# Layer 0's second sign-weight product: seven half-size products in place of eight, and layer 1's large weights loaded later

## The chip, the cores and the metric

One Trainium2 chip, all 8 cores. Each core computes one of the eight batch entries (4096 tokens x 1024) by itself, with the same program; there are no exchanges between cores. The metric is the device time of the slowest core, in microseconds. Weights are prepared on the host (transposed, cast to bf16); everything that depends on x runs on the chip.

## The reference

Two layers, each `x + attention(LN(x)) + ffn(LN(x))`. The change lies in layer 0's ffn, and the loads it moves are those of layer 1:

```python
# layer 0, ffn: weights replaced by their sign times the mean size of their row
alpha = mean(abs(w), axis=1);  bw = alpha * sign(w)
h   = gelu(einsum('bsd,hd->bsh', xn, bw1) + b1)      # 1024 -> 4096
out = einsum('bsh,dh->bsd', h, bw2) + b2             # 4096 -> 1024
# layer 1, attention: v = xn @ Wv.T, turned by exp(i t f), summed over t, turned back, @ Wo.T
# layer 1, ffn: logits = xn @ W_in.T + b_in; silu of the nodes on each tree's path; @ W_out.T
```

## The kernel before, in words

Three stages follow each other on every core: `stage_attn` (layer norm, the attention of layer 0 and the signs of w1), `stage_ffn` (layer 0's ffn, the sum with x and with the attention, and layer 1's layer norm) and `stage_fg` (all of layer 1). Within a stage each engine has its own program (`pe_prog`, `act_prog`, `dve_prog`, `pool_prog`, `sync_prog`), run in the order written; they meet at counting semaphores only. There is no planner: the order of work is the order of these loops.

`stage_ffn` cuts 4096 tokens into NCH = 8 chunks q of 512. For a chunk, `layer1(q)` makes 32 tiles (NTT) of the hidden layer: tile j is 8 matmuls of 128 x 512 with the signs of w1 as weights, into one of four PSUM banks `ph`; ScalarE's `gelu` (L1322) turns each into bf16, in `hC`. `layer2(q)` then takes the four rows s of 128 tokens (row i = 4q + s): the weights are 128 tokens of `hC`, the moving operand the signs of w2 (`sw2`, fp8, 32 slices j of 1024 columns), 32 matmuls of 512 columns for each of two column halves n, into `po[i % 2]` (L1285). The order is layer1(0), layer1(1), layer2(0), layer2(1), then layer1(q), layer2(q) for q from 2. Every product of hC and signs must still be scaled by alpha (`a2`).

Around it:
- GpSimd loads w2 in eight pieces into the four slots of `wst` (L1215). ScalarE makes signs of them (`sign2`, L1314), placed between the gelus of the first two chunks; VectorE sums their sizes (`size2`, L1384, L1386). TensorE adds those over the partitions with a matrix of ones (L1295) after row 0, and VectorE scales the result into `a2` (L1395).
- For each row VectorE multiplies the PSUM row by `a2` (L1465), adds it to `xo` (L1468), takes statistics (L1470 to L1473); ScalarE takes the root (L1328); VectorE normalises into `xnb` (`normalize`, L1402, L1406). SyncE stores both and loads the row four further on (L1146); GpSimd adds x to it by DMA (L1220).
- VectorE and ScalarE also make the tables of cos and sin for layer 1, in two parts of 2048 columns, in chunks 2 and 3.
- Layer 1's weights come by GpSimd's queue: wv after the signs (L1227), win in chunk 3 (L1233), wout when the last layer1 is done (L1240), wo when the last row is done (L1243). All tensors have fixed places in SBUF, and a load may start when what lies there is dead.

`stage_fg` starts with `v_tiles(0)` (64 matmuls, L1591) into four banks that ScalarE empties (L1678), then the logits (L1610), the tree's ancestors (L1621), and the output: `from_tree` (L1626, needs wout) and `from_memory` (L1633, needs wo). VectorE turns and sums the memory (`rotor`), with GpSimd's small operations for the carry (L1568 to L1574).

## Time and profile before

| | us |
|---|---|
| median of 3 runs | 2489.23 |
| fastest, slowest of the 3 | 2485.05, 2850.93 |
| span of the profiled execution, slowest core | 2485.8 |
| span of the other cores in it | 2472.4 to 2483.6 |
| TensorE busy | 2454.2 |
| VectorE, ScalarE, GpSimd busy | 1205.8, 742.3, 409.5 |

The page gives no other time for the profiled execution than its span; it lies 3.4 us under the median. The run of 2850.93 us stands alone. Busy time of TensorE counts overlapping matmuls once, so it says that matmuls were under way, and not at what rate.

### The profile page before, as it was taken

How to read it: one execution, taken by the hardware profiler on the slowest of the kernel's cores; microseconds unless marked ns; L12 is line 12 of the kernel's file. 1: busy time of each engine (PE TensorE's matmuls, PEld its weight loads, DVE VectorE, ACT ScalarE, POOL GpSimd, SP SyncE). 2: the span in 40 equal slices, each digit the busy share in tenths (PEclk: the TensorE clock that was granted, in tenths of full speed). 3: DMA queues.
4: the chain of work that ended last, by engine and by line, in shares of the span. 5: the costliest groups of instructions: out<-in, count | busy, mean ns of one | idle time of the engine just before them, and what ended most of it. 6: DMA issues, size and time to landing. Idle time of an engine off the chain costs nothing.

```text
span 2485.8 us, 33570 instructions; the slowest of 8 cores (2472.4 to 2485.8 us)
## 1 busy us (share of the span) xinstructions
PE 2454.2 (99%) x12292; PEld 1157.6 (47%) x12292; DVE 1205.8 (49%) x1440; ACT 742.3 (30%) x1108; POOL 409.5 (16%) x497
## 2 busy tenths in 40 slices
PE   8999998999999999999999999999999999999998
PEld 5554444444444444444444444444444444444443
DVE  5666656334456338233322112020478875577562
ACT  3455455333333137204242221304122112112210
POOL 1111111223357700000001000000111221121000
PEclk9999999999999999999999999999999999999999
DMA  8899769655556666452419132232822202212210
GB/s 221 196 214 211 177 186 269 192 189 192 187 190 209 186 143 120 91 140 50 121 26 186 47 89 77 60 89 47 168 62 80 85 21 66 85 40 57 74 68 34
DMA packets 128017, 307.32 MB, mean 124 GB/s; under 512 B 41712, under 2 KB 62576, under 8 KB 118640
## 3 DMA queue, kind: packets, MB, share of 16 engines
q1 hardware_dynamic: 89264, 189.30, 23.8%
q0 software_dynamic: 36288, 111.68, 21.7%
q10 hardware_dynamic: 2304, 4.20, 0.6%
q8 instruction: 101, 1.65, 0.3%
q14 instruction: 60, 0.49, 0.1%
HBM read 227.55 MB, written 109.05 MB: 135 GB/s over the span
## 4 chain that ended last, share of the span: by engine, by line
PE 92%; DMA 4%; DVE 1%; issue 1%; ACT 1%; POOL 0%; ACTq 0%; DVEq 0%; SPq 0%; POOLq 0%
PE ff_po L1285 18%; PE at_fe L594 17%; PE ff_ph L1267 17%; PE fg_ps L1610 9%; PE at_fe L558 7%; PE fg_po L1626 4%; PE fg_pm L1626 4%; PE fg_ps L1591 4%; PE at_fe L543 4%; DMA e_h<-at_est 2%; PE fg_pm L1633 2%; PE fg_po L1633 2%; PE fg_pm L1621 1%; DMA at_xt<-x 1%; DMA ff_wst<-w2T 1%
## 5 line engine op out<-in xcount | busy, mean ns | idle before, releaser
L594 PE MATMUL at_fe<-at_fT,at_aT 128*128 128x512 bf16 x2048 | 453.6, 380 | 0.0
L1267 PE MATMUL ff_ph<-ff_xc,ff_sw 128*128 128x512 bf16 x2048 | 443.3, 379 | 2.0 <-ACT ff_hC L1322 2.0
L1285 PE MATMUL ff_po<-ff_sw,ff_hC 128*128 128x512 fp8e4 x2048 | 443.3, 379 | 0.3 <-ACT ff_sw L1314 0.3
L1267 PEld LDWEIGHTS ff_ph<-ff_xc,ff_sw 128*128 128x128 fp8e4 x2048 | 200.3, 98 | 243.8 <-issue 2.6
L1285 PEld LDWEIGHTS ff_po<-ff_sw,ff_hC 128*128 128x128 bf16 x2048 | 200.3, 98 | 242.6 <-issue 1.4
L594 PEld LDWEIGHTS at_fe<-at_fT,at_aT 128*128 128x128 bf16 x2048 | 198.6, 98 | 233.2 <-issue 6.3
L1322 ACT ACTIVATE ff_hC<-ff_ph,ff_b,at_a 128x512 bf16<-128x512 f32 x256 | 198.1, 777 | 258.0 <-PE ff_ph L1267 257.8
L558 PE MATMUL at_fe<-at_fC 128*128 128x512 bf16 (+3 forms) x1152 | 236.8, 361 | 1.9 <-ACT at_fC L731 1.0
L1610 PE MATMUL fg_ps<-fg_xn,fg_win 128*128 128x512 bf16 x1024 | 230.2, 379 | 0.0
L1693 ACT ACTIVATE fg_acts<-fg_ps,fg_binc 128x512 bf16<-128x512 f32 x128 | 86.8, 686 | 444.0 <-DVE fg_dec L1774 437.7
L1465 DVE TENSOR_TENSOR ff_po<-ff_po,ff_a 128x1024 f32<-128x1024 f32 x32 | 39.4, 1232 | 253.0 <-PE ff_po L1285 252.9
L558 PEld LDWEIGHTS at_fe<-at_fC 128*128 128x128 bf16 x1152 | 108.6, 98 | 111.9 <-issue 3.8
L1610 PEld LDWEIGHTS fg_ps<-fg_xn,fg_win 128*128 128x128 bf16 x1024 | 100.2, 98 | 120.8
L1722 DVE TENSOR_TENSOR_SCAN fg_sums<-fg_ones,fg_carry,fg_prod 128x512 f32<-128x512 bf16 x128 | 153.9, 1262 | 1.6 <-POOL fg_carry L1574 1.6
L1220 POOL DMA_DIRECT2D ff_xo<-x x32 | 27.3, 918 | 722.2 <-DMA ff_xo<-x1p_h 722.2
L1402 DVE RECIPROCAL ff_st<-ff_st 128x1 f32<-128x1 f32 x32 | 5.2, 164 | 288.6 <-ACT ff_st L1328 288.6
L720 ACT ACTIVATE at_aT<-at_ein 128x2048 bf16<-128x2048 f32 x36 | 68.8, 1910 | 199.0 <-DVE at_ein L881 199.0
L1759 DVE SCALAR_TENSOR_TENSOR fg_msk<-fg_pm,fg_need,fg_acts 128x512 bf16<-128x512 f32 x128 | 90.1, 746 | 72.8 <-PE fg_pm L1621 68.7
L1568 POOL TENSOR_TENSOR fg_cprod<-fg_sums,fg_rot 128x2 f32<-128x2 f32 x28 | 53.8, 1920 | 422.0 <-DVE fg_sums L1722 422.0
L543 PE MATMUL at_fe<-at_xT,at_wn 128*128 128x512 bf16 x512 | 115.3, 386 | 4.9 <-ACT at_est L648 3.7
L1626 PE MATMUL fg_po<-fg_wout,fg_msk 128*128 128x512 bf16 x512 | 116.9, 382 | 1.4 <-DVE fg_msk L1759 1.2
L648 ACT COPY at_est<-at_fe 128x512 f32<-128x512 f32 (+2 forms) x144 | 77.2, 550 | 131.0 <-PE at_fe L558 94.1
(151 smaller groups left out, 2485.9 us busy)
## 6 DMA issues: line engine op xcount, KB each, us to landing
at_ein<-e_h SPq DMA_DIRECT2D x64, 1024.0 KB, 7.0
e_h<-at_est POOLq DMA_DIRECT2D x72, 512.0 KB, 10.0
at_xt<-x SPq DMA_DIRECT2D x32, 512.0 KB, 7.1
...
```

Source lines behind the costliest of these rows:

```text
L543: ins = tensor.matmul(bank(u), wn[:, o:o + 128], xT[:, k * 512:(k + 1) * 512], start=(k == 0), stop=(k == NKT - 1))
L558: ins = tensor.matmul(bank(u)[:, c:512], fC[:, a * 4096 + k * 512 + r * 128:a * 4096 + k * 512 + (r + 1) * 128], fC[:, q * 4096 + k * 512 ...
L594: ins = tensor.matmul(pfe[i % 2][:, n * 512:(n + 1) * 512], aT[s % 2][:, t * 2048 + b * 512 + r * 128:t * 2048 + b * 512 + (r + 1) * 128], ...
L1267: ins = tensor.matmul(ph[r % 4][:], sw1[:, o:o + 128], xc[:, (1 - q % 2) * 4096 + k * 512:(1 - q % 2) * 4096 + (k + 1) * 512], start=(k == ...
L1285: ins = tensor.matmul(po[i % 2][:, n * 512:(n + 1) * 512], hC(q)[:, j * 512 + s * 128:j * 512 + (s + 1) * 128], sw2[:, j * 1024 + n * 512: ...
L1322: scalar.activation(out=hC(q)[:, j * 512:(j + 1) * 512], in_=ph[r % 4][:], func=AF.Gelu, scale=a1[:, j:j + 1], bias=b1[:, j:j + 1]).then_i ...
L1591: ins = tensor.matmul(ps[k % 4][:], wv[:, c * 1024 + k * 128:c * 1024 + (k + 1) * 128], xn[:, x0 + c * 512:x0 + (c + 1) * 512], start=(c = ...
L1610: ins = tensor.matmul(ps[j % 4][:], win[:, c * 2048 + j * 128:c * 2048 + (j + 1) * 128], xn[:, x0 + c * 512:x0 + (c + 1) * 512], start=(c ...
L1626: tensor.matmul((po if s % 2 == 0 else pm)[:, n * 512:(n + 1) * 512], msk[:, j * 512 + s * 128:j * 512 + (s + 1) * 128], wout[:, j * 1024 ...
L1633: ins = tensor.matmul((po if s % 2 == 0 else pm)[:, n * 512:(n + 1) * 512], rr[:, r0 + k * 512 + s * 128:r0 + k * 512 + (s + 1) * 128], wo ...
L1722: vector.tensor_tensor_scan(out=dst[:, k * 512:(k + 1) * 512], data0=ones[:], data1=src[:, k * 512:(k + 1) * 512], initial=carry[:, col:co ...
L1759: vector.scalar_tensor_tensor(out=msk[:, j * 512:(j + 1) * 512], in0=pm[:, half * 512:(half + 1) * 512], scalar=need[:, half:half + 1], in ...
```

## The change

The second product, per unit u of 256 tokens (two rows, m = 0 or 1 within a chunk of 512), is written as a 2 x 2 product of blocks: A11 and A12 are the first 128 tokens with the first and second half of the 4096 hidden columns, A21 and A22 the second 128 tokens; B11, B12, B21, B22 are the quarters of the signs of w2 (hidden halves by output halves). Instead of eight block products there are seven (`product`, 16 matmuls of 512 columns each), in this order:

| product | of | needs first |
|---|---|---|
| P1 | A11, B11 | |
| P5 | S1 = A21 + A22, T1 = B12 - B11 | `sums` |
| P6 | S2 = S1 - A11, T2 = B22 - T1 | `head` |
| P2 | A12, B21 | |
| P7 | S3 = A11 - A21, T3 = B22 - B12 | bank of P1 copied |
| P4 | A22, T4 = B21 - T2 | bank of P6 read |
| P3 | S4 = A12 - S2, B22 | `s4`, P1 + P2 taken |

C11 = P1 + P2; with U2 = P1 + P6 and U4 = U2 + P5: C12 = U4 + P3, C21 = U2 + P7 + P4, C22 = U2 + P7 + P5. The sums T1, T2 (VectorE) and T3, T4 (GpSimd) are made once, in fp8; T3 takes the place of B12. The sums S are made per chunk and unit by VectorE in bf16, S3, S2 and S4 in the place of A21, A11 and A12. Even units use the banks `ph`, odd ones `po`. Each quarter C is scaled by `a2` and added to `xo` in operations of 512 columns.

Also: w2's pieces are loaded in the order 0, 4, 1, 5, 2, 6, 3, 7; the signs are placed at every 1.5 tiles in place of 1.75; rows are normalised one unit later, in pairs; all chunks from 2 on share one buffer of `xc`, the other holds the f32 quarters; the tables are made in four parts of 1024 columns in chunks 2 to 5; in layer 1, wv is loaded after the tables, win after the last layer1, wout in two halves after P7 and P3 of the last unit, wo behind it, and the second transposed load of xn1 after the last row. The semaphores of the loads of w1's signs are joined in fours.

The core of the diff:

```diff
-    at("wout", NTILE * 1024, BF16, 128 * K)
-    at("wo", NKT * 1024, BF16, 64 * K)
-    at("msk", NTILE * 512, BF16, 80 * K)
-    at("win", NKT * NTILE * 128, BF16, 32 * K)
-    at("wv", NKT * 1024, BF16, 96 * K)
-    at("cosu", NKT * 512, BF16, 112 * K)
-    at("sinu", NKT * 512, BF16, 120 * K)
+    at("wout", NTILE * 1024, BF16, 64 * K)
+    at("wo", NKT * 1024, BF16, 96 * K)
+    at("msk", NTILE * 512, BF16, 112 * K)
+    at("win", NKT * NTILE * 128, BF16, 128 * K)
+    at("wv", NKT * 1024, BF16, 48 * K)
+    at("cosu", NKT * 512, BF16, 32 * K)
+    at("sinu", NKT * 512, BF16, 40 * K)
...
+        def t3_sum(g):
+            _, b12, _, b22 = quarters(g)
+            gpsimd.wait_ge(act_s, 8 * (g + 1))
+            gpsimd.wait_ge(dve_t1, g + 1)
+            gpsimd.tensor_sub(out=b12, in0=b22, in1=b12, saturate=False).then_inc(gp_t, 1)
+        def t4_sum(g):
+            _, _, b21, _ = quarters(g)
+            gpsimd.wait_ge(act_s, max(8 * (g + 1), 28))
+            gpsimd.wait_ge(dve_2, 7)
+            gpsimd.wait_ge(dve_t2, g + 1)
+            gpsimd.tensor_sub(out=piece(t4, g), in0=b21, in1=piece(t2, g), saturate=False).then_inc(gp_t, 1)
         for i in range(4):
             add_x(i)
-        gpsimd.wait_ge(act_s, NTT)
-        gpsimd.wait_ge(dve_2, 8)
+        for g in range(3):
+            t3_sum(g)
+        for g in range(3):
+            t4_sum(g)
+        t3_sum(3)
+        t4_sum(3)
+        for i in range(4, 24):
+            add_x(i)
+        gpsimd.wait_ge(fg_act, 15)
         gpsimd.dma_start(out=fg_wv[:].rearrange("p (k n) -> p k n", k=NKT),
                          in_=d["d_WvT"].rearrange("(k p) n -> p k n", p=128)).then_inc(fg_sem["ld_wv"], 16)
-        for i in range(4, 16):
+        for i in range(24, NTT):
             add_x(i)
-        gpsimd.wait_ge(fg_act, 9)
+        gpsimd.wait_ge(pe_h, NTT * NCH)
         for g in range(4):
             gpsimd.dma_start(
                 out=fg_win[:].rearrange("p (k n) -> p k n", k=NKT)[:, :, g * 512:(g + 1) * 512],
                 in_=d["d_WinT"].rearrange("(k p) n -> p k n", p=128)[:, :, g * 512:(g + 1) * 512]).then_inc(fg_sem["ld_win%d" % g], 16)
-
-        for i in range(16, NTT):
-            add_x(i)
-        gpsimd.wait_ge(pe_h, NTT * NCH)
-        gpsimd.dma_start(out=fg_wout[:].rearrange("p (k n) -> p k n", k=NTILE),
-                         in_=d["d_WoutT"].rearrange("(k p) n -> p k n", p=128)).then_inc(fg_sem["ld_wout"], 16)
-        gpsimd.wait_ge(pe_o, NTT)
+        for half in range(2):
+            gpsimd.wait_ge(pe_o, _products(2 * NCH - 1, P3 if half else P7))
+            gpsimd.dma_start(out=fg_wout[:, half * 8192:(half + 1) * 8192].rearrange("p (k n) -> p k n", k=NTILE // 2),
+                             in_=d["d_WoutT"].rearrange("(k p) n -> p k n", p=128)[:, half * 8:half * 8 + 8, :]).then_inc(
+                                 fg_sem["ld_wout"], 16)
         gpsimd.dma_start(out=fg_wo[:].rearrange("p (k n) -> p k n", k=NKT),
                          in_=d["d_WoT"].rearrange("(k p) n -> p k n", p=128)).then_inc(fg_sem["ld_wo"], 16)
     bl.gpsimd(pool_prog)
...
+        def unit(u):
+            q, m = u // 2, u % 2
+            h = hC(q)
+            top, low = 2 * m * 128, (2 * m + 1) * 128
+            h_done = NTT * (max(q, 1) + 1)
+            def product(n, rows, signs):
+                for j in range(16):
+                    ins = tensor.matmul(bank(u, n), rows(j), signs(j), start=(j == 0), stop=(j == 15))
+                ins.then_inc(pe_o, 1)
+            if u == 0:
+                tensor.wait_ge(act_s, NTT)
+            elif u == 1:
+                tensor.wait_ge(at_dve_o, NTT)
+            else:
+                tensor.wait_ge(dve_o, 4 * (u - 1))
+            tensor.wait_ge(act_h, h_done - 3)
+            product(1, lambda j: h[:, j * 512 + top:j * 512 + top + 128], lambda j: sw2[:, j * 1024:j * 1024 + 512])
+            tensor.wait_ge(act_h, h_done)
+            tensor.wait_ge(dve_s, 8 * q + 7)
+            if u == 0:
+                tensor.wait_ge(dve_t1, 4)
+            elif u == 1:
+                tensor.wait_ge(dve_a2, 1)
+            product(3, lambda j: s1[:, j * 256 + m * 128:j * 256 + (m + 1) * 128], lambda j: t1[:, j * 512:(j + 1) * 512])
+            tensor.wait_ge(dve_s2, u + 1)
+            if u == 0:
+                tensor.wait_ge(dve_t2, 4)
+            product(2, lambda j: h[:, j * 512 + top:j * 512 + top + 128], lambda j: t2[:, j * 512:(j + 1) * 512])
+            product(4, lambda j: h[:, (16 + j) * 512 + top:(16 + j) * 512 + top + 128],
+                    lambda j: sw2[:, (16 + j) * 1024:(16 + j) * 1024 + 512])
+            tensor.wait_ge(dve_p1, u + 1)
+            tensor.wait_ge(dve_s, 8 * (q + 1))
+            if u == 0:
+                tensor.wait_ge(gp_t, 7)
+            product(1, lambda j: h[:, j * 512 + low:j * 512 + low + 128], lambda j: sw2[:, j * 1024 + 512:(j + 1) * 1024])
+            tensor.wait_ge(dve_u2, u + 1)
+            if u == 0:
+                tensor.wait_ge(gp_t, 8)
+            product(2, lambda j: h[:, (16 + j) * 512 + low:(16 + j) * 512 + low + 128], lambda j: t4[:, j * 512:(j + 1) * 512])
+            if u == 0:
+                tensor.wait_ge(dve_0, 2)
+                tensor.wait_ge(dve_2, 8)
+                tensor.wait_ge(at_dve_o, NTT)
+                for n in range(2):
+                    ins = tensor.matmul(po[1][:, n * 512:(n + 1) * 512], ones[:], sum2[:, n * 512:(n + 1) * 512], start=True, stop=True)
+                ins.then_inc(pe_a, 1)
+            tensor.wait_ge(dve_s4, u + 1)
+            tensor.wait_ge(dve_c11, u + 1)
+            product(4, lambda j: h[:, (16 + j) * 512 + top:(16 + j) * 512 + top + 128],
+                    lambda j: sw2[:, (16 + j) * 1024 + 512:(17 + j) * 1024])
         def layer2(q):
...
+            for n in range(NTT):
+                if r == 8 + 3 * n // 2:
...
+        def t1_sum(g):
+            b11, b12, _, _ = quarters(g)
+            vector.wait_ge(act_s, max(8 * (g + 1), 20))
+            vector.tensor_sub(out=piece(t1, g), in0=b12, in1=b11, saturate=False).then_inc(dve_t1, 1)
+        def t2_sum(g):
+            _, _, _, b22 = quarters(g)
+            vector.wait_ge(act_s, max(8 * (g + 1), 24))
+            vector.wait_ge(dve_t1, g + 1)
+            vector.tensor_sub(out=piece(t2, g), in0=b22, in1=piece(t1, g), saturate=False).then_inc(dve_t2, 1)
+        def halves(q):
+            return hC(q)[:].rearrange("p (j m s c) -> p j m s c", j=NTT, m=2, s=2)
+        def sums(q):
+            h = halves(q)
+            if q:
+                vector.wait_ge(pe_o, _products(2 * q - 1, P5))
+                vector.wait_ge(dve_s2, 2 * q)
+            else:
+                vector.wait_ge(act_s, NTT)
+                vector.wait_ge(dve_2, 8)
+            s1v = s1[:].rearrange("p (j m c) -> p j m c", j=16, m=2)
+            for g in range(4):
+                vector.wait_ge(act_h, NTT * q + 20 + 4 * g)
+                a11, a21, a22 = h[:, 4 * g:4 * g + 4, :, 0, :], h[:, 4 * g:4 * g + 4, :, 1, :], h[:, 16 + 4 * g:20 + 4 * g, :, 1, :]
+                vector.tensor_add(out=s1v[:, 4 * g:4 * g + 4, :, :], in0=a21, in1=a22).then_inc(dve_s, 1)
+                vector.wait_ge(dve_s, 8 * q + 2 * g + 1)
+                vector.tensor_sub(out=a21, in0=a11, in1=a21).then_inc(dve_s, 1)
+        n_c = 0
+        def chain(ins):
+            nonlocal n_c
+            n_c += 1
+            ins.then_inc(dve_c, 1)
+        def head(u):
+            q, m = u // 2, u % 2
+            vector.wait_ge(pe_o, _products(u, P1))
+            if u:
+                vector.wait_ge(dve_o, 4 * u)
+            vector.tensor_copy(out=p1s[:], in_=bank(u, 1)).then_inc(dve_p1, 1)
+            a11 = halves(q)[:, 0:16, m, 0, :]
+            vector.wait_ge(dve_s, 8 * (q + 1))
+            vector.tensor_sub(out=a11, in0=s1[:].rearrange("p (j m c) -> p j m c", j=16, m=2)[:, :, m, :], in1=a11).then_inc(dve_s2, 1)
+        def mid(u):
+            vector.wait_ge(pe_o, _products(u, P6))
+            vector.wait_ge(dve_p1, u + 1)
+            vector.tensor_add(out=u2s[:], in0=bank(u, 2), in1=p1s[:]).then_inc(dve_u2, 1)
+            vector.wait_ge(dve_u2, u + 1)
+            chain(vector.tensor_add(out=u4s[:], in0=bank(u, 3), in1=u2s[:]))
+        def s4(u):
+            q, m = u // 2, u % 2
+            vector.wait_ge(pe_o, _products(u, P2))
+            vector.wait_ge(dve_s2, u + 1)
+            a12 = halves(q)[:, 16:32, m, 0, :]
+            vector.tensor_sub(out=a12, in0=a12, in1=halves(q)[:, 0:16, m, 0, :]).then_inc(dve_s4, 1)
+            vector.tensor_add(out=p1s[:], in0=bank(u, 4), in1=p1s[:]).then_inc(dve_c11, 1)
+        def x_at(i, n):
+            return xo[:, (i % 4) * D + n * 512:(i % 4) * D + (n + 1) * 512]
+        def add_row(i, n, c):
+            chain(vector.tensor_mul(out=c, in0=c, in1=a2[:, n * 512:(n + 1) * 512]))
+            vector.wait_ge(ld_a[i % 4], 16 * (i // 4 + 1))
+            vector.wait_ge(dve_c, n_c)
+            vector.tensor_add(out=x_at(i, n), in0=c, in1=x_at(i, n)).then_inc(dve_o, 1)
+        def c11(u):
+            vector.wait_ge(dve_c11, u + 1)
+            vector.wait_ge(dve_a2, 1)
+            add_row(2 * u, 0, p1s[:])
+        def late(u):
+            vector.wait_ge(pe_o, _products(u, P7))
+            vector.wait_ge(dve_c, n_c)
+            chain(vector.tensor_add(out=u2s[:], in0=bank(u, 1), in1=u2s[:]))
+            vector.wait_ge(dve_c, n_c)
+            chain(vector.tensor_add(out=c22s[:], in0=bank(u, 3), in1=u2s[:]))
+        def rest(u):
+            vector.wait_ge(dve_a2, 1)
+            vector.wait_ge(dve_c, n_c)
+            add_row(2 * u + 1, 1, c22s[:])
+            vector.wait_ge(pe_o, _products(u, P4))
+            chain(vector.tensor_add(out=u2s[:], in0=bank(u, 2), in1=u2s[:]))
+            vector.wait_ge(dve_c, n_c)
+            add_row(2 * u + 1, 0, u2s[:])
+            vector.wait_ge(pe_o, _products(u, P3))
+            chain(vector.tensor_add(out=u4s[:], in0=bank(u, 4), in1=u4s[:]))
+            vector.wait_ge(dve_c, n_c)
+            add_row(2 * u, 1, u4s[:])
+            vector.wait_ge(dve_o, 4 * (u + 1))
...
+        for k in range(6):
+            size2(k)
+        for g in range(3):
+            t1_sum(g)
+        for g in range(3):
+            t2_sum(g)
+        for k in (6, 7):
+            size2(k)
+        t1_sum(3)
+        t2_sum(3)
+        sums(0)
+        for u in range(2 * NCH):
+            q = u // 2
+            if u % 2 == 0 and 2 <= q <= 5:
+                table(q - 2)
+                if q == 5:
+                    table_ends()
+            if u % 2 == 0 and q >= 2:
+                sums(q)
+            head(u)
+            if u == 1:
+                sums(1)
+            elif u and u % 2 == 0:
+                normalize(2 * u - 2)
+                normalize(2 * u - 1)
+            mid(u)
+            if u % 2 == 1:
+                normalize(2 * u - 2)
+                normalize(2 * u - 1)
+            s4(u)
+            if u:
+                c11(u)
+            late(u)
+            if u == 0:
+                vector.wait_ge(pe_a, 1)
+                vector.wait_ge(dve_2, 8)
+                for n in range(2):
+                    ins = vector.tensor_scalar(out=a2[:, n * 512:(n + 1) * 512], in0=po[1][:, n * 512:(n + 1) * 512],
+                                               scalar1=1.0 / T, scalar2=None, op0=ALU.mult)
+                ins.then_inc(dve_a2, 1)
+                c11(u)
+            rest(u)
+        normalize(NTT - 2)
+        normalize(NTT - 1)
```

## Rows read from the trace of the kernel before

**Rows 1.** The page, busy time and share of the span; x instructions.

```profile
PE 2454.2 (99%) x12292; PEld 1157.6 (47%) x12292; DVE 1205.8 (49%) x1440; ACT 742.3 (30%) x1108; POOL 409.5 (16%) x497
```

**Rows 2.** The page, costliest groups: busy us, mean ns | idle before.

```profile
L1285 PE MATMUL ff_po<-ff_sw,ff_hC 128*128 128x512 fp8e4 x2048 | 443.3, 379 | 0.3 <-ACT ff_sw L1314 0.3
```

**Rows 3.** The chain that ended last, 880 to 1900: start, us, what.

```profile
1730.02 55.25 PE ff_po L1285 x256
1785.27 13.87 PE fg_ps L1591 x64
...
1844.03 6.91 PE fg_po L1626 x32
```

**Rows 4.** Timeline, last row of the stage: start, us, what [idle before].

```profile
1785.11 14.03 PE L1591 MATMUL fg_ps<-fg_xn,fg_wv 128*128 128x512 bf16 x64
1785.38 1.23 DVE L1465 TENSOR_TENSOR ff_po<-ff_po,ff_a 128x1024 f32<-128x1024 f32 x1 [7.91 <-PE ff_po L1285]
...
1786.72 1.23 DVE L1468 TENSOR_TENSOR ff_xo<-ff_po,ff_xo 128x1024 f32<-128x1024 f32 x1
...
1788.05 0.69 DVE L1470 BATCH_NORM_STATS2 ff_st<-ff_xo 128x6 f32<-128x512 f32 x1
1788.66 0.68 DVE L1471 BATCH_NORM_STATS2 ff_st<-ff_xo 128x6 f32<-128x512 f32 x1
...
1789.73 0.29 ACT L1328 ACTIVATE ff_st<-ff_st,ff_epsc 128x1 f32<-128x1 f32 x1 [13.51 <-DVE ff_st L1473]
...
1791.34 2.05 ACT L1678 CAST fg_vv<-fg_ps 128x512 bf16<-128x512 f32 x4
```

**Rows 5.** VectorE's groups by line and shape, whole span.

```profile
L1406 DVE TENSOR_SCALAR ff_xnb<-ff_xo,ff_st 128x1024 bf16<-128x1024 f32 x32 | 26.0, 812 | 5.6 <-DVE ff_st L1402 5.1
...
L1707 DVE TENSOR_TENSOR fg_prod<-fg_vv,fg_cosu 128x1024 bf16<-128x1024 bf16 x32 | 21.9, 683 | 2.1 <-ACT fg_vv L1678 1.2
```

**Rows 6.** Timeline, first layer2: a size sum, the last sign, row 0.

```profile
970.04 7.22 DVE L1384 TENSOR_REDUCE ff_a<-ff_wst 128x1024 f32<-128x4096 bf16 x1
...
1008.56 1.04 ACT L1314 ACTIVATE ff_sw<-ff_wst 128x1024 fp8e4<-128x1024 bf16 x1
...
1009.85 13.97 PE L1285 MATMUL ff_po<-ff_sw,ff_hC 128*128 128x512 fp8e4 x64 [0.35 <-ACT ff_sw L1314]
1023.66 1.88 PE L1295 MATMUL ff_ph<-ff_sum,ff_ones 128*128 128x512 f32 x4
...
1026.07 1.29 DVE L1395 TENSOR_SCALAR ff_a<-ff_ph 128x512 f32<-128x512 f32 x2 [38.82 <-PE ff_ph L1295]
```

**Rows 7.** One line of the attention stage: ns min/median/max.

```profile
L881 DVE TENSOR_TENSOR at_ein<-at_ein,at_mrow x36: 2277/2288/4215, 414.9 to 829.6; 128x2048 f32<-128x2048 f32 x36
```

**Rows 8.** Timeline of VectorE and GpSimd in the attention stage.

```profile
744.03 6.41 DVE L881 TENSOR_TENSOR at_ein<-at_ein,at_mrow 128x2048 f32<-128x2048 f32 x2
...
744.61 3.69 POOL L385 TENSOR_TENSOR at_zp<-at_aT 128x1024 f32<-128x1024 bf16 x1
748.44 3.13 POOL L389 TENSOR_TENSOR at_zc<-at_zp 128x512 f32<-128x512 f32 x1
751.72 2.12 POOL L385 TENSOR_TENSOR at_zp<-at_aT 128x1024 f32<-128x1024 bf16 x1
753.98 1.26 POOL L391 TENSOR_TENSOR at_zp<-at_zp 128x512 f32<-128x512 f32 x1
```

**Rows 9.** Timeline of TensorE, start of the span.

```profile
20.66 15.47 PE L543 MATMUL at_fe<-at_xT,at_wn 128*128 128x512 bf16 x64 [1.05 <-DVE at_xT L799]
...
44.80 13.98 PE L543 MATMUL at_fe<-at_xT,at_wn 128*128 128x512 bf16 x64
```

**Rows 10.** Busy us (x) by engine in three stretches, clock, DMA share, GB/s.

```profile
20.00:25.00 5.00, 4.34 (x14) 1.70 (x15) 0.60 (x2) 0.69 (x1) 0.00 (x0) 0.63 1.02 220
1800.00:1818.00 18.00, 18.00 (x86) 8.16 (x84) 12.11 (x17) 5.28 (x8) 2.12 (x6) 1.00 0.98 229
1818.00:1844.00 26.00, 26.00 (x122) 11.79 (x121) 22.97 (x27) 8.80 (x14) 2.96 (x7) 1.00 0.00 1
```

More of the change, by code:

```diff
@@ L1071, in place_fg, with _products @@
     ctx.fg, ctx.fg_sem = t, sems
+W2_ORDER = (0, 4, 1, 5, 2, 6, 3, 7)
+P1, P5, P6, P2, P7, P4, P3 = range(1, 8)
+def _products(u, which):
+    return 7 * u + which
 def stage_ffn(ctx, x_dram, xn_dram, x1p_dram, s1_dram, x1_dram, xn1_dram):
@@ L1248, in layer1 @@
         def layer1(q):
[L1249 removed]
+            tensor.wait_ge(ld_xc[q == 1], 16 * (q if q >= 2 else 1))
             for j in range(NTT):
@@ L1526, in sync_prog @@
         d = ctx.t
-        last = NTT - 1
-        sync.wait_ge(ff["dve_n"], NTT)
-        sync.dma_start(out=xn1_dram[last * 128:(last + 1) * 128, :], in_=ff["xnb"][:, 3 * D:4 * D]).then_inc(ff["st_n"][3], 16)
+        for b in range(4):
+            sync.wait_ge(ff["st_n"][b], 16 * 2)
+        sync.wait_ge(ff["dve_o"], 4 * 2 * NCH)
+        load_xn(sync, 1)
         for i in range(4):
```

261 lines of the change are left out of this document (116 added, 145 removed).

## The prediction, made before the changed kernel ran

> **What bounds the kernel now.** I read the page's head first: TensorE is busy for 99% of the 2485.8 us span, no other engine for more than half [rows 1]. The table of groups then gives the part that changes, the second sign layer: 2048 matmuls of 512 columns [rows 2]. The duration there (379 ns) overlaps the next matmul, so the rate is read from the chain that ended last: 55.25 us for 256 of them, 0.2158 us each, and the next stage's matmuls start where the last one ends [rows 3]. TensorE goes through all 16 half chunks of this stage without waiting for VectorE. So every matmul removed is time gained, unless something that hid behind it now ends last; and what is to be costed is where TensorE waits. VectorE's duty in one row of output (128 tokens) is two operations on 1024 columns, two half statistics and an aggregate, then ScalarE's root, all behind a row of matmuls of 13.8 us [rows 4].
>
> **Matmuls removed.** A unit of 256 tokens took 2 rows x 2 column halves x 32 = 128 matmuls; now it takes 7 products x 16 = 112. For 16 units: 256 fewer, 256 x 0.2158 = 55.3 us. Shapes and types are those of before (bf16 weights, fp8 moving), so I keep the rate. One product lasts 16 x 0.2158 = 3.45 us, a unit 24.2 us.
>
> **VectorE per unit.** Prices: normalising a row takes 0.81 us, a bf16 operation of two inputs on 1024 columns 0.68 [rows 5]. Two operations on 512 f32 columns from PSUM take 1.29 together [rows 6]; statistics on 512 are 0.69 and the next starts 0.61 later [rows 4], so 512 columns cost 0.69, and an independent follower overlaps by 0.08, where a dependent one starts 0.10 after the end (1785.38 + 1.23, then 1786.72). In f32, 1024 more columns cost 1.06 us (2.29 for 2048 [rows 7] against 1.23); in bf16 half of that, so 2048 columns take 1.22. A unit then has 16 operations on 512 columns (11.0), the two sums S2 and S4 (2.4), statistics (3.2), two rows normalised (2.2) and some fifteen dependences (1.5): 20.4 us of 24.2. It fits, with 4 us to spare. The first-order question is thus not load but order.
>
> **Odd units.** The unit before ends with P3, and only then can its last quarter be added, scaled, added to x, and the statistics of two rows taken: 0.27 us after the boundary (as the eviction in [rows 4]) start three operations (2.3 us), statistics of two rows follow (3.1 us), and at 5.7 us comes head: copy P1, form S2, ready at 7.5 us. TensorE needs S2 after P1 and P5, at 6.91, and starts 0.25 us after its release, as it did behind the last sign [rows 6]. That is 7.75 - 6.91 = 0.85 us of waiting. There are seven such units, 3 to 15 odd: 6.0 us. Even units from 4 on follow a first sign layer of 55 us; their head is free at P1's end and S2 is ready at 5.6 us: nothing. The cover there is VectorE's idle time, and without it they would pay the same 0.85 us.
>
> **Unit 1** pays more. In unit 0 the column sums of |w2| go through TensorE after P4 (1.9 us, as before [rows 6]) and VectorE cannot scale any quarter until it has them: it starts 0.5 us behind them, 2.9 us before unit 1 begins, and then has 1.3 (a2) + 1.6 + 1.6 + 2.4 + 2.4 (the four quarters) + 3.1 (statistics) + 1.8 (copy, S2), which ends at 11.3; 11.6 - 6.91 = 4.7 us. Unit 2 has the sums of chunk 1 (5.6 us) in unit 1 ahead of it; its own wait comes to 1.3 us.
>
> **Getting T1 to T4 ready** is the step with most in it. VectorE ends the sixth of its eight size sums at 969.9, and each costs 7.2 us for the reduction and 1.2 for the add [rows 4, 6]. The last sign ends at 1009.6, behind tile 62 of 64; tiles take 1.73 us, and the signs now end behind tile 54, the 24th behind tile 42: 995.8 and 975. VectorE must fit in four T1, four T2 and the S sums of chunk 0 before P5 of unit 0. No row shows an fp8 operation of two inputs on VectorE. It lies between 1.22 (the bf16 rate) and 2.29 us (2048 f32 [rows 7]); I take 2.29, as no row has a packed rate for anything but 16-bit data. The Trainium skill (VectorE: DVE Perf Modes, What auto-detection actually checks) has two elements per cycle for two inputs only if every tensor is 16-bit, which would mean 2.29 too; at 1.22 this part would be some 8 us shorter.
>
> GpSimd has eight such operations, T3 and T4. The nearest row is 2.12 us for 1024 results, so 4.2 us for 2048 [rows 8]. By itself that is hidden: 34 us, and T3 is wanted 13.8 us into unit 0. But VectorE and GpSimd exclude each other here: at 744 VectorE has two operations of 2.29 us to do and takes 6.41 us (one of the 36 took 4.2), while GpSimd's 2.12 us operation takes 3.69 and its 1.26 us operation 3.13 [rows 7, 8]. Each waits for the whole operation of the other. The walk, with GpSimd entering wherever VectorE pauses for a dependence:
> VectorE T1(0,1) to 974.5; GpSimd T3(0) to 978.7; T1(2), T2(0..2) to 987.7; T3(1), T3(2) beside the size sum, whose add waits until 996.2 and ends 997.4; T4(0), T4(1) beside the last size sum to 1006; add and T1(3) to 1009.5; T4(2) to 1013.7; T2(3) and the first S sum to 1016.7; T3(3) to 1020.9; two S operations to 1022.2; T4(3) to 1026.4; the rest of the S sums that P5 needs to 1029.2. P5 could have started at 1013.0: 16.4 us. Without the exclusion the same list ends at 1011.3 and costs nothing.
>
> With so long a pause TensorE's clock is at stake. In the first 25 us of the span, after short work and pauses, 64 matmuls took 15.47 us where the same later took 13.98 [rows 9]; the granted clock over their first 5 us was 0.63 of full, a mixture of 1.2 and 2.4 GHz, and 1.00 in every later stretch that I read [rows 10]. That is 1.5 us for one return; after a pause this long I put 2.1 us.
>
> **Moved loads.** The weight of the tree's logits (4 MB) is issued from GpSimd's queue behind the last adds of x, some 16 us into unit 14: 33 us before the next stage, which wants it 14 us in, and 18 us at 229 GB/s. The output weight's first half starts 7 us before the stage. The output weight's second half and Wo follow P3: 4 MB against 2 MB before. The queues were busy until 1818 and then stood still until the first use at 1844.0 [rows 3, 10]: 26 us of cover; 2 MB more at 229 GB/s plus a transposing load need about 9 + 9 us. Hidden, with 8 us left; without cover it would cost what is beyond that. xc has a single buffer, whose load has some 40 us. The tables are four in place of two and lie in VectorE's idle time under the first layer.
>
> **Border to the next stage.** ScalarE's first copy of the V tiles came at 1791.34 and ended 0.1 us before TensorE wanted the bank (1785.11 + 6.93) [rows 4]. It follows the root of the last row, which now comes 1.2 us later (three operations and two rows of statistics in place of two and one): 1.2 us.
>
> **Sum.** -55.3 + 16.4 + 2.1 + 4.7 + 1.3 + 6.0 + 1.2 = -23.6 us: profile 2485.8 to 2462.2. Of the runs shown the median is 2489.2, 3.4 us above the profiled span; I take the same offset: 2465.6.
>
> **Rivals.** (a) *No exclusion on this path*: GpSimd gets its turns without delaying VectorE. For: the rows show it for f32 operations alone. Against: its cause there does not look like one of type.  -55.3 + 13.2 = -42: 2447.
> (b) *Sums cost more than bf16 rows say*: S sums read and write pieces of 128 columns, the row 1024 contiguous. If they run at 2.29 for 2048, odd units pay 1.9 instead of 0.85 (+7.4), unit 1 and 2 some 3 more, the S sums of chunk 0 4.3 more: +15, 2480. Against: nothing shows a stride to matter.
> (c) *GpSimd slow on fp8*, the one that can end above 2489: at 8.4 us each, all eight operations outlast VectorE's own work and the walk ends at 1055, not 1029; from there each further microsecond per operation adds over 6 us. The gain is gone at 8.2 us each, and at 10 us the time is 2500. Against: bf16 and f32 inputs cost nearly the same per result (2.12 for 1024, 1.26 for 512 [rows 8]), so type seems not to matter. The Trainium skill (GPSIMD Engine Reference, Elementwise — side-by-side cycle accounting) has 4.5 us for 2048 f32; with it the sum would be 2 us higher.
> (d) *VectorE is never late*: statistics overlap better than I think, and only (a)'s small terms remain in part: below 2439.
>
> **How the numbers follow.** Forecast 0.50; (a) 0.20; (b) 0.15; (c) 0.07; (d) 0.05; anything else 0.03. The range 2441 to 2488 takes in the forecast, (a) and (b) and the bounds of the unknown terms (VectorE fp8 1.22 to 2.29, the wait of P5 0 to 35 us), and leaves out about 0.15. A difference of 2% (50 us) is about what a measurement of this kernel can tell from none. Faster by that needs nearly the whole 55.3 us: 0.05, case (d). Slower by that needs over 15 us per GpSimd operation: 0.02. The rest, 0.93, is within 2%.
>
> **What would show it.** 1792 second-layer matmuls in place of 2048 at 0.216 us. TensorE waiting for a VectorE S sum once, before the second product of unit 0, for some 16 us, with GpSimd's and VectorE's T operations stretched to 4 to 7 us around it; if both are unstretched, (a). Seven waits for S2 of 0.85 us, one of 4.7, one of 1.3; if 1.9, (b) and S2 rows of 2.3 us. GpSimd operations over 8 us with no VectorE operation beside them: (c). A wait for the output weights at the first tree product would break the step on the loads.

## The result, and the profile after

The changed kernel takes 2475.92 us (median of 5 runs), the kernel before 2491.66 (5 runs beside it). The ratio is 0.9951, interval 0.9937 to 0.9964: 9 to 16 us less, where 23.6 were forecast. The direction was right, the size about twice too large. Runs in which one die ran at a lower clock than the other are left out of this ratio, and of all ratios and times that follow.

The profiled execution took 2470.64 us, its slowest core 2469.1. The page's head answers to [rows 1]: 256 matmuls fewer, 54.2 us less TensorE work, but the span is only 16.7 us shorter: TensorE stands still for 69.1 us in place of 31.6.

```profile
PE 2400.0 (97%) x12036; PEld 1129.9 (46%) x12036; DVE 1419.1 (57%) x1756; ACT 747.7 (30%) x1118; POOL 448.4 (18%) x506
```

What TensorE waited for in the kernel after (engine, line, releaser: us in total, times, longest):

```profile
PE ff_ph L1327 <- DVE ff_s L1506: 18.8, 1, 18.8
PE fg_ps L1803 <- DMA fg_xn<-xn_h: 9.8, 1, 9.8
PE ff_po L1327 <- DVE ff_hC L1525: 7.6, 8, 3.6
...
PE fg_ps L1803 <- ACT fg_vv L1890: 1.4, 1, 1.4
```

The first, third and fourth stand in the prediction with about these sizes. The second does not: TensorE waits for the second transposing load of the next stage, and it does so on all eight cores: 9.5 to 11.6 us on seven of them and 19.1 us on core 1, where the weights of the next stage take some 10 us longer to land than on the others. What holds them back there is not shown.

Cut at the border of the stages, the two profiles say the same. From the first matmul of the ffn stage to the first V tile the kernel before took 888.4 us (896.72 to 1785.11, core 6), the kernel after 864.95 (892.62 to 1757.57, core 2): 23.4 less, where the terms of that stage sum to 24.8. From there to the end: 700.7 before, 711.5 after, 10.8 more, where 1.2 was forecast. (The remaining 4.1 us of the 16.7 lie ahead of the stage. They belong to the choice of the core: its first matmul starts between 885.6 and 896.7 over the eight cores before, between 887.2 and 893.1 after.)

TensorE in unit 0 and in unit 1 (timeline: start, us, what [idle before]):

```profile
1005.64 3.62 PE L1327 MATMUL ff_ph<-ff_sw,ff_hC 128*128 128x512 fp8e4 x16
1028.09 5.45 PE L1327 MATMUL ff_ph<-ff_t,ff_s 128*128 128x512 fp8e4 x16 [18.83 <-DVE ff_s L1506]
1033.37 3.62 PE L1327 MATMUL ff_ph<-ff_t,ff_hC 128*128 128x512 fp8e4 x16
...
1063.00 5.06 PE L1327 MATMUL ff_po<-ff_t,ff_hC 128*128 128x512 fp8e4 x16 [3.57 <-DVE ff_hC L1525]
```

The wait ahead of P5 is there, and the product behind it takes 5.45 us in place of 3.62. The granted clock shows why (busy us by engine in a stretch, clock, DMA share, GB/s): a mixture of 1.2 and 2.4 GHz after the pause, then full speed.

```profile
1028.00:1034.00 6.00, 5.91 (x19) 2.32 (x20) 2.37 (x3) 0.00 (x0) 0.00 (x0) 0.68 0.01 3
1034.00:1040.00 6.00, 6.00 (x29) 2.74 (x28) 1.38 (x2) 0.00 (x0) 0.00 (x0) 1.00 0.00 0
```

VectorE and GpSimd ahead of that wait, from two timelines:

```profile
1007.68 5.91 DVE L1481 TENSOR_TENSOR ff_t<-ff_sw 128x2048 fp8e4<-128x2048 fp8e4 x1
1013.70 2.29 DVE L1487 TENSOR_TENSOR ff_t<-ff_sw,ff_t 128x2048 fp8e4<-128x2048 fp8e4 x1
1015.90 4.31 DVE L1506 TENSOR_TENSOR ff_s<-ff_hC 128x1024 bf16<-128x1024 bf16 x1
1020.32 4.12 DVE L1508 TENSOR_TENSOR ff_hC<-ff_hC 128x1024 bf16<-128x1024 bf16 x1
1024.37 0.68 DVE L1506 TENSOR_TENSOR ff_s<-ff_hC 128x1024 bf16<-128x1024 bf16 x1
```

```profile
999.05 12.39 POOL L1262 TENSOR_TENSOR ff_t<-ff_sw,ff_t 128x2048 fp8e4<-128x2048 fp8e4 x3 [13.00 <-DVE ff_sum L1476]
1013.74 5.93 POOL L1255 TENSOR_TENSOR ff_sw<-ff_sw 128x2048 fp8e4<-128x2048 fp8e4 x1 [2.29 <-DVE ff_t L1481]
1019.63 4.26 POOL L1262 TENSOR_TENSOR ff_t<-ff_sw,ff_t 128x2048 fp8e4<-128x2048 fp8e4 x1
```

An S operation takes 0.68 us alone and 4.31 when it meets GpSimd's T3(3), 4.12 when it meets T4(3). That is a whole GpSimd operation each time. The Trainium skill (SBUF — State Buffer, SBUF: two separate sides) has the pair of ports that the two engines share as an exclusive lock for the whole instruction, also against a VectorE operation with two inputs in SBUF. The trace agrees.

At the border, TensorE and SyncE's queue:

```profile
1803.19 0.60 PE L1833 MATMUL fg_pm<-fg_dec,fg_paths 128*128 128x512 bf16 x2
1813.56 5.25 PE L1803 MATMUL fg_ps<-fg_xn,fg_wv 128*128 128x512 bf16 x16 [9.78 <-DMA fg_xn<-xn_h]
```

```profile
1766.46 42.24 SPq L1730 DMA_TRANSPOSE fg_xn<-xn_h  x1
```

The transposing load holds its queue for 42.24 us. Of the eight transposing loads the quickest lands 9.0 us after its issue, the median one 9.6. Before, the same load was issued at 1748.94, ahead of the big weights (1761.2, 1786.1), and held the queue for 6.16. In the diff it has moved: the sync program of the next stage issues it, once its buffer is free of the f32 quarters of the new product, which lie in the same place. GpSimd's queue shows what is ahead of it now, and a stretch of the load's time (columns as above) shows the 16 DMA engines busy throughout, with a share of 1.07:

```profile
1724.23 3.57 POOL L1281 DMA_DIRECT2D fg_win<-WinT  x4 [0.21 <-issue]
1751.44 0.88 POOL L1286 DMA_DIRECT2D fg_wout<-WoutT  x1 [23.65 <-PE ff_po L1327]
1758.45 0.87 POOL L1286 DMA_DIRECT2D fg_wout<-WoutT  x1 [6.14 <-PE ff_po L1327]
1759.38 0.87 POOL L1289 DMA_DIRECT2D fg_wo<-WoT  x1
```

```profile
1766.00:1790.00 24.00, 23.93 (x111) 10.87 (x112) 17.69 (x22) 9.01 (x15) 3.38 (x6) 1.00 1.07 202
```

Wo landed 52.2 us after its issue, at 1811.6, the transposing load at 1813.3. So 10 MB of weights took 87 us, from 1724.2 to 1811.6: 8.7 us for one MB, not the 4.5 of the prediction.

### The profile page after: what moved, and what is told of

Read it like the earlier page. It is cut to its first block, busy times and chain, and to the rows that moved or that the text cites. A ratio compares the mean times of both kernels' runs of the same rounds, so it can differ in the third digit from the quotient of the medians.

```text
span 2469.1 us, 33952 instructions; the slowest of 8 cores (2459.4 to 2469.1 us)
## 1 busy us (share of the span) xinstructions
PE 2400.0 (97%) x12036; PEld 1129.9 (46%) x12036; DVE 1419.1 (57%) x1756; ACT 747.7 (30%) x1118; POOL 448.4 (18%) x506
## 4 chain that ended last, share of the span: by engine, by line
PE 84%; DMA 6%; DVE 6%; issue 3%; ACT 1%; POOL 0%; DVEq 0%; SPq 0%; ACTq 0%; POOLq 0%
PE at_fe L594 17%; PE ff_ph L1313 15%; PE fg_ps L1822 8%; PE ff_ph L1327 7%; PE at_fe L558 7%; PE ff_po L1327 6%; PE fg_po L1838 4%; PE fg_pm L1838 4%; PE at_fe L543 4%; PE fg_ps L1803 4%; DMA e_h<-at_est 2%; PE fg_pm L1845 2%; PE fg_po L1845 2%; DMA fg_xn<-xn_h 2%; PE fg_pm L1833 1%
## 5 line engine op out<-in xcount | busy, mean ns | idle before, releaser
L1506 DVE TENSOR_TENSOR ff_s<-ff_hC 128x1024 bf16<-128x1024 bf16 x32 | 25.7, 804 | 226.3 <-ACT ff_hC L1410 226.1
L1803 PE MATMUL fg_ps<-fg_xn,fg_wv 128*128 128x512 bf16 x512 | 114.8, 383 | 11.2 <-DMA fg_xn<-xn_h 9.8
L1838 PE MATMUL fg_pm<-fg_wout,fg_msk 128*128 128x512 bf16 x512 | 115.6, 379 | 0.0
L1327 PE MATMUL ff_po<-ff_sw,ff_hC 128*128 128x512 fp8e4 x512 | 114.4, 379 | 0.0
```

The costliest lines, as they stand in the source:

```text
L1327: ins = tensor.matmul(bank(u, n), rows(j), signs(j), start=(j == 0), stop=(j == 15))
L1803: ins = tensor.matmul(ps[k % 4][:], wv[:, c * 1024 + k * 128:c * 1024 + (k + 1) * 128], xn[:, x0 + c * 512:x0 + (c + 1) * 512], start=(c = ...
L1838: tensor.matmul((po if s % 2 == 0 else pm)[:, n * 512:(n + 1) * 512], msk[:, j * 512 + s * 128:j * 512 + (s + 1) * 128], wout[:, j * 1024 ...
```

## Experiments

Each kernel is compared with the kernel before on the same chip, and the figure in brackets is the 95% interval of the ratio. Theory: two causes stand behind the loss. GpSimd's last operations hold VectorE ahead of P5, as forecast, and the transposing load comes late behind the moved weight loads, which was not forecast. Rivals stand in each expectation.

**1. GpSimd waits until the first S2 sum is done.** Hold back three of its T operations:

```diff
-        for g in range(3):
+        for g in range(2):
             t4_sum(g)
+        gpsimd.wait_ge(dve_s2, 1)
+        t4_sum(2)
         t3_sum(3)
```

> The last three T operations of GpSimd (T4 of group 2, T3 and T4 of group 3) wait until S2 of unit 0 is formed; nothing else changes. Exclusion theory: VectorE's list no longer has them in between, so P5 of unit 0 starts about 8 us after P1's end in place of 18.8; the three operations (12.7 us) then lie under P6, P2 and P7, and P7 or P4 wait 2 to 3 us for them. Net 7 to 8 us less waiting in unit 0, 2 us less at half clock: ratio to before about 0.991. Rival (VectorE's own list, with fp8 at one element per cycle, is what is late): P5 still waits 18 us, and P7 waits for GpSimd on top, ratio 0.996 to 0.998.

Measured: 0.9896 [0.987, 0.9923], from two runs of 2458.37 and 2462.05 us.

```profile
1018.00 6.39 PE L1329 MATMUL ff_ph<-ff_t,ff_s 128*128 128x512 fp8e4 x16 [6.62 <-DVE ff_s L1508]
```

```profile
1020.61 3.83 POOL L1262 TENSOR_TENSOR ff_t<-ff_sw,ff_t 128x2048 fp8e4<-128x2048 fp8e4 x1 [13.34 <-DVE ff_hC L1527]
1024.39 3.83 POOL L1255 TENSOR_TENSOR ff_sw<-ff_sw 128x2048 fp8e4<-128x2048 fp8e4 x1
```

The wait of P5 falls from 18.8 to 6.6 us, the S operations take 0.69 us, and a GpSimd operation that meets no VectorE operation takes 3.83 us. The exclusion is the cause of most of that wait. P7 and P4, which need T3 and T4, wait for nothing, where 2 to 3 us were expected.

**2. GpSimd computes a sixteenth of each T3 and T4 piece.** The rest of T4 is zero, the rest of T3 is the sign block as it was; the products keep their size.

```diff
-            gpsimd.tensor_sub(out=b12, in0=b22, in1=b12, saturate=False).then_inc(gp_t, 1)
+            gpsimd.tensor_sub(out=b12[:, :, 0:32], in0=b22[:, :, 0:32], in1=b12[:, :, 0:32], saturate=False).then_inc(gp_t, 1)
```

(and the same for T4, after a memset of T4.)

> GpSimd's eight T operations work on 128 of 2048 columns each (T3 and T4 are left out but for a sixteenth), with one fill of T4's place by GpSimd. VectorE's work is untouched. Exclusion theory: VectorE's T1 and T2 operations all take 2.3 us and the S sums 0.7; P5 of unit 0 waits 0 to 2 us in place of 18.8, and no clock is lost there: 19 to 21 us less, ratio about 0.987. Rival (VectorE's own list is late): P5 still waits 15 us or more, ratio 0.994 to 0.995.

Measured: 0.9868 [0.9852, 0.9885].

```profile
995.64 3.62 PE L1332 MATMUL ff_ph<-ff_sw,ff_hC 128*128 128x512 fp8e4 x16
999.10 3.62 PE L1332 MATMUL ff_ph<-ff_t,ff_s 128*128 128x512 fp8e4 x16
```

```profile
PE fg_ps L1808 <- DMA fg_xn<-xn_h: 21.7, 1, 21.7
```

P5 follows P1 at once. VectorE's own list was thus never the bound. The 21.7 us are those of the slowest core alone. Its first MB of the logits' weight landed 22.7 us after its issue, on the other seven cores 13.1 to 16.6 us, and these wait 7.7 to 10.8 us, no longer than in the changed kernel: an earlier end of the stage does not lengthen the wait, since the weights are issued behind work of this stage and move with it. One such late core stands in several of the profiles, as core 1 did in that of the changed kernel.

**3. The second half of the output weight, and with it Wo, waits for the transposing load** (the memset of the carries goes ahead of it):

```diff
             gpsimd.wait_ge(pe_o, _products(2 * NCH - 1, P3 if half else P7))
+            if half:
+                gpsimd.wait_ge(fg_sem["ld_xn1"], 16)
```

> GpSimd issues the second half of the output weights and Wo only when the second transposed load of xn1 has landed (the carry's memset goes ahead of the wait). Theory that these 4 MB (as bf16) crowd the transposed load: it lands 10 to 15 us after its issue in place of 46.9, the wait of 9.8 us before the V tiles of chunk 1 and 1.8 us at lower clock are gone; the output weights come later and may cost 0 to 5 us at the first tree product. Ratio about 0.991 to 0.993. Rival (the load is slow by itself at this place, from the stores and its late issue): it still takes over 40 us, the wait stays, and the weights make a second wait of 20 us or more: ratio above 1.000.

Measured: 0.9906 [0.9889, 0.9923], 11 us less than the changed kernel (by the two intervals 6 to 17). There is no wait for the transposing load on any core and none for the output weight; three cores wait 0.6 to 1.5 us for Wo, and one waits 3.9 us for masks. The load landed 20.4 us after its issue, later than the 10 to 15 expected.

```profile
1767.40 16.83 SPq L1733 DMA_TRANSPOSE fg_xn<-xn_h  x1
```

This prices the unforecast wait: 0.0045 of 2484 is 11 us, and the profile has 9.8 for the wait and 1.6 for the clock behind it.

**4. Statistics of a pair of rows behind the next unit's S2 sum** (`stats(u - 1)` after `head(u)` for unit 2 and the odd units; without a diff, since it only moves calls).

> Where units follow each other directly (units 1, 2 and the odd ones), the statistics of the two rows just made (3.1 us on VectorE) come after the next unit's P1 copy and S2 in place of before. Theory that S2 is late by VectorE's order alone: the seven waits of 0.58 us for S2 vanish, that of unit 1 falls from 3.6 to about 0.5 and with it 1.4 us at lower clock: 7 to 9 us less in all, ratio about 0.992. Rival (S2 waits for the semaphore of P1, the copy or the port): the waits stay, ratio 0.995. The statistics themselves still fit in the unit, so nothing new should wait; if VectorE is fuller than I read it, the wait moves to S4 before P3.

Measured: 2464.28 and 2468.67 us, ratio about 0.993, without an interval, so the time alone does not settle it. Its profile tells more:

```profile
1057.26 3.61 PE L1327 MATMUL ff_po<-ff_t,ff_hC 128*128 128x512 fp8e4 x16 [0.55 <-DVE ff_hC L1525]
```

```profile
PE ff_po L1327 <- DVE ff_hC L1525: 0.5, 1, 0.5
PE ff_ph L1327 <- DVE ff_hC L1525: 0.4, 1, 0.4
```

Nine waits of 8.2 us in all become two of 0.9 (and one of 0.2), and the product in unit 1 keeps the full clock, worth 1.4 more: some 8.5 us by the profile, about 5 by the ratio. The order of VectorE's list, not its load, was the bound there.

**5 and 6. The kernel before, with the loads at the border placed as in the changed one, all but the weight of the logits; and with the transposing load alone moved.** Eight products, everything else as before. Both have this edit, and in 5 the output weight also goes in two halves behind rows 30 and 31:

```diff
-                if i == 4 * (NCH - 1):
-                    sync.wait_ge(pe_h, NTT * NCH)
-                    load_xn1(1)
...
+        for b in range(4):
+            sync.wait_ge(ff["st_n"][b], 16 * 2)
+        load_xn(sync, 1)
```

> The kernel before, with its eight products, and only the loads at the border placed as in the changed kernel: the second transposing load is issued behind the store of the last row (about 1792) in place of 1748.9, the tree's output weight goes in two halves behind the last row but one and the last row, and Wo behind it. Nothing is left out. Theory (a transposing load crawls while casting loads run): it takes about 42 us and lands about 1839, while TensorE wants it 46 us after the first V tile, about 1831: a wait of about 8 us and 1.6 us at the lower clock, ratio about 1.004. Rival (the loads are a sum of bytes, and the 10 us in the changed kernel come from seven products or from the earlier arrival): it lands within 25 us, no wait, ratio 1.000.

> The kernel before with the second transposing load alone issued behind the last row's store; the output weight and Wo stay where they were (issued about 1761 and 1786). Nothing is left out. Theory: it shares the queues with the rest of one weight and with Wo, so it takes 20 to 35 us and still lands before 1831: no wait, ratio 1.000. Rival (its place alone, and not the loads beside it, makes the wait): it takes over 40 us, a wait of some 8 us, ratio about 1.004.

Measured: 1.0001 [0.9989, 1.0014] and 0.9997 [0.9987, 1.0008]. For 5 the theory missed, which wanted a wait of 8 us: there is none.

```profile
1792.57 32.40 SPq L1520 DMA_TRANSPOSE fg_xn<-xn_h  x1
```

```profile
1785.35 17.64 SPq L1518 DMA_TRANSPOSE fg_xn<-xn_h  x1
```

The landings gave the better form. In 5 Wo landed at 1824.3 and the transposing load at 1827.4; in 6 at 1801.7 and 1805.0; in the changed kernel at 1811.6 and 1813.3; in experiment 3, where the first half is the last ahead of it, at 1782.8 and 1787.8. It lands 1.7 to 5.0 us behind the last weight load that was issued before it (0.9 to 5.0 over the slowest cores of the changed kernel and all twelve experiments). What counts is then the whole backlog, and in 5 the weight of the logits (4 MB) was not in it.

**9. The same with the weight of the logits in the backlog**, issued behind the last add of x:

```diff
         gpsimd.wait_ge(fg_act, 9)
-        for g in range(4):
-            gpsimd.dma_start(
...
         for i in range(16, NTT):
             add_x(i)
         gpsimd.wait_ge(pe_h, NTT * NCH)
+        for g in range(4):
+            gpsimd.dma_start(
...
         for half in range(2):
             gpsimd.wait_ge(pe_o, NTT - 1 + half)
```

> The kernel before, as in the run with the loads at the border moved, and with the 4 MB weight of the logits loaded late too: behind the last add of x (about 1761), then the output weight's halves and Wo. Nothing is left out. Theory (the transposing load lands 2 to 5 us behind the last of the weight loads that were issued before it; 10 MB of weights took 87 us in the changed kernel): Wo lands about 1849, the transposing load about 1851, TensorE wants it about 1831: a wait of 18 to 22 us, then matmuls at the lower clock, ratio 1.007 to 1.009. Rival (the wait in the changed kernel comes from the seven products, not from the loads): no wait, ratio 1.000.

Measured: 1.004 [1.0024, 1.0055]; Wo landed at 1841.2, the transposing load at 1842.9.

```profile
1843.15 6.52 PE L1593 MATMUL fg_ps<-fg_xn,fg_wv 128*128 128x512 bf16 x16 [9.87 <-DMA fg_xn<-xn_h]
```

The same wait, 9.2 to 10.9 us on all cores, in a kernel with no seven products in it. The theory's mechanism held and its size did not: 10 MB took 81.7 us, not 87, and TensorE asked at 1833.3, not 1831. The moved loads alone make this kernel slower, by 10 us (6 to 14 by the interval).

**10. Wo alone held back** (`wait_ge(ld_xn1, 16)` behind both halves):

> The changed kernel with Wo alone held until the transposing load has landed; the output weight's second half stays in front of it. Nothing is left out. Theory (queue of weight loads ahead of it): the transposing load lands 2 to 5 us behind that half, which now comes at about 1790: 26 to 29 us after its issue, before 1803.6, no wait, ratio 0.991 as with both held. Rival (any weight load beside it slows it at a rate of its own): over 37 us, a wait that remains, ratio over 0.993.

Measured: 0.9967 [0.9953, 0.998]. The transposing load landed 33.1 us after its issue, at 1800.0, 2.7 behind the second half (1797.3), and TensorE no longer waits for it; yet the kernel is no faster than the changed one. The wait moved:

```profile
PE fg_pm L1833 <- DVE fg_msk L1971: 12.2, 3, 11.1
```

```profile
1800.95 0.87 POOL L1291 DMA_DIRECT2D fg_wo<-WoT  x1 [41.27 <-issue]
1801.84 0.20 POOL L1778 TENSOR_TENSOR fg_cprod<-fg_sums,fg_rot 128x2 f32<-128x2 f32 x1
```

```profile
1803.13 2.46 DVE L1934 TENSOR_TENSOR_SCAN fg_sums<-fg_ones,fg_carry,fg_prod 128x512 f32<-128x512 bf16 x2 [13.16 <-POOL fg_carry L1784]
```

The experiment's own wait did it. GpSimd stood at it from 1759.7 until 1800.9, behind it were the carries that VectorE's scan needs, behind the scan the masks, and behind these TensorE. Of the expectation, the place behind the half and the missing wait for the load came true; the half was 7 us later than expected (1797.3 for 1790), and the time missed.

**7. Another order of the T operations.** VectorE takes its first T sums before and between its last two size sums; GpSimd, after one T4, waits for VectorE's first S2 before its other four operations; the column sums of |w2| go ahead of P4. GpSimd's part:

```diff
-        for g in range(3):
-            t4_sum(g)
-        t3_sum(3)
-        t4_sum(3)
+        t4_sum(0)
+        gpsimd.wait_ge(dve_s2, 1)
+        t3_sum(3)
+        for g in range(1, 4):
+            t4_sum(g)
```

> The changed kernel with another order of the T operations: VectorE takes T1 and T2 of the early groups between its size sums 6 and 7; GpSimd, after T3(0 to 2) and one T4, waits for VectorE's first two S operations before its other four; the column sums of |w2| go ahead of P4. Nothing is left out. Theory (the mutual exclusion with GpSimd near the end is what delays the S sums): the wait before the second product of unit 0 falls from 18.8 us to under 2, S sums take 0.69 us again, a wait of up to 5 us turns up before P7 or P4; net 14 us less, ratio about 0.989. Rival (the same GpSimd operations delay something else by as much): ratio 0.994 or more.

Measured: 0.988 [0.984, 0.992].

```profile
PE fg_ps L1806 <- DMA fg_xn<-xn_h: 21.0, 1, 21.0
...
PE ff_ph L1328 <- POOL ff_t L1262: 3.0, 1, 3.0
```

P5 starts at once, P4 waits 3.0 us, and its matmuls take 1.7 us longer behind that. The wait of unit 1 falls too, from 3.6 to 0.6 us, which it does in neither 1 nor 2; so this kernel already has part of what 4 gains. The 21.0 us are again those of one late core, the slowest; the other seven wait 7.6 to 10.2 us.

**8. The edits of 3, 4 and 7 together.**

> The changed kernel with three edits together: the T order of the run before, the statistics of a row pair behind the next unit's S2 sum, and the second half of the output weight and Wo held until the transposing load has landed. Nothing is left out. If the three causes are separate, their gains add: about 14 + 7 + 10 us against the changed kernel, no wait over 5 us on TensorE between the second sign layer and the tree, ratio about 0.982. Rival (one wait hides another, as an earlier end meets a later load): 0.987 or more.

Measured: 2435.72 us, 0.9811 [0.9791, 0.983], 35 us under the changed kernel (1.4%) and 1.9% under the kernel before. The gains of 7 (18 us), 3 (11) and 4 (5 to 8.5, partly in 7 already) sum to about as much, so the causes add up as far as the intervals can tell. The core that ended last waits 6.3 us for masks, as in experiment 10: it is a late core, whose transposing load landed 36.6 us after its first V tile, where on the others it was 27 to 32.

**11. As 8, but Wo alone held:**

> The changed kernel with the T order, the later statistics and Wo alone held (in place of both loads). Nothing is left out. The earlier the layer ends, the less of the 87 us of weight loads is done: the output weight's second half lands some 62 us after the first weight was issued (1691), about 1755 to 1762, the transposing load at about 1762, wanted about 1770: no wait, ratio 0.981 as with both held, and no wait for Wo. Rival: the earlier end brings the wait back, over 3 us, ratio over 0.983.

Measured: 0.9842 [0.9817, 0.9867]. Neither side had it: there is no wait for the transposing load, but 8 to 13 us for masks on every core, as in 10. This expectation was written before the result of 10 was known.

**12. As 8, with both loads behind GpSimd's first group of carries:**

```diff
+                if n == 0:
+                    gpsimd.wait_ge(ld_xn[1], 16)
+                    gpsimd.dma_start(out=wout[:, 8192:16384].rearrange("p (k n) -> p k n", k=NTILE // 2),
...
+                    gpsimd.dma_start(out=wo[:].rearrange("p (k n) -> p k n", k=NKT),
```

> As the run with all three edits, but the output weight's second half and Wo stand behind GpSimd's first group of carry operations of the next stage, so that the wait for the transposing load no longer holds them. Nothing is left out. Theory (that wait held the carries, VectorE's scans and TensorE for 6.3 us on the core that ended last, none on most cores): waits of TensorE for masks fall to 1.2 us on every core, the ratio to 0.979 to 0.980. Rival (the masks were late for another reason): the wait of 2 to 6 us stays on one or two cores, ratio 0.981 or more.

Measured: 0.9823 [0.9804, 0.9842]. The waits for masks are 1.2 us at most on every core, as forecast, but the time is not to be told from that of 8, and the ratio is not the 0.979 to 0.980 expected. The profile does not test the theory either: it has no late core (the load landed at most 30 us after the first V tile), and at such landings the cores of 8 waited no more than 0.3 us longer than those of 12. Six cores wait at most 1.0 us for Wo, two 1.4 and 1.8.

## Why the prediction was off, step by step

**Moved loads: this step failed.** It said "Hidden, with 8 us left"; it cost 9.8 us of waiting and 1.6 of clock, 11 us by experiment 3 and 10 by experiment 9. Two things were wrong in it.
The price: "2 MB more at 229 GB/s" took the rate of a stretch [rows 10] for that of landed weights. The program keeps layer 1's weights as f32 in memory and GpSimd's loads cast them on the way (the text ahead of the prediction has them as bf16 from the host; that is a mistake), and the KB of the page are those written. Rows of the kernel before would have told, of the output weight and, from the chain of [rows 3], of the second chunk's first V tile:

```profile
L1240 POOL DMA_DIRECT2D fg_wout<-WoutT x1: 1297/1297/1297, 1761.2 to 1761.2; - x1
...
DMA to landing us min/median/max: 38.6/38.6/38.6
```

```profile
1829.79 3.45 PE fg_ps L1591 x16
```

4 MB in 38.6 us are 9.6 us for one MB, half the rate.
The deadline: the 26 us of cover were counted up to the first tree product at 1844, which wants the output weight. The transposing load is wanted by the V tiles of the next chunk, at 1829.8 in the kernel before: 44.5 us after the first V tile and 14 us ahead of 1844. And it had moved behind the weights. By the prediction's own times the weights are issued from 33 us before the stage, and with the border's wait the load is wanted 46 us into it: 79 us, where 10 MB at 9.6 us each take 96. That is a wait of 17 us for a load that ends behind all the weights ahead of it; that it does so is what experiments 3, 5, 6, 9 and 10 added, and no row of the kernel before shows it.

**Matmuls removed**: 256 fewer, 1792 at the old rate. Right.

**The wait of P5**: 18.8 us for 16.4 (15.3 to 18.9 over the cores), the stretched operations of 4 to 6 us where the walk had them, its cause shown by 1 and 2. Rival (a) is out. So is (d): ten waits for VectorE stayed. The fp8 operations take 2.29 us on VectorE as forecast, 3.83 on GpSimd for 4.2 forecast; rival (c) is out.

**S2 waits**: 3.6 us in unit 1 for 4.7, 0.6 in unit 2 for 1.3, 0.57 in each of seven odd units for 0.85: 8.2 for 12.0. Part of that is a matter of counting. An idle time in a row starts at the end of the last matmul, which overlaps the next by 0.17 us (3.62 us in the row, 3.45 by the rate), so each pause delays TensorE by 0.17 more than it says. An odd unit is then delayed by 0.73 us for 0.85 forecast, and the walk came out almost step by step: in unit 15 S2 is ready 7.5 us after the boundary, as forecast, and P6 starts 0.14 us later, not 0.25. Rival (b) is out: S2 takes 1.22 us.

**Clock**: 1.8 us behind P5's wait for 2.1, but the return was counted once. It came again behind unit 1's wait (1.4) and at the border (1.6).

**Border**: 1.4 for 1.2.

The forecast's sum with the measured terms: -55.3 + 18.8 + 1.8 + 3.6 + 1.4 + 0.6 + 4.0 + 1.4 + 9.8 + 1.6 = -12.3, and the ratio gives -12.2. Of the 11.3 us between it and the forecast, 11.4 are the moved loads; the rest cancels. That the sum meets the ratio to 0.1 us is luck. With the 0.17 us of each of the ten pauses the terms of the ffn stage make 23.4 us less, which is what the profiles have; those of the border make 13.1 us more, which the profiles also have up to the first tree product (58.8 us after the first V tile before, 71.9 after). But from there to the end the profile after is 2.3 us shorter, and why is not shown.

**Open.** Why a transposing load ends only behind the weight loads is not shown. The Trainium skill (DMA: Bandwidth & Descriptors, Queues, rings and completion order) has each of the 16 engines alternate between queues by packets. If the two shared evenly, the load of 9.6 us would need about 20, by estimate; it took 46.9, so this trace does not bear out even shares. Packets of unequal size could be the reason; no run tried that.
